# Edge traffic beside a mixer: indices copied by ScalarE, a buffer of sums for every tile of a round, two banks for the edge products

### What is the reference?

```python
xn = _layernorm(x, axis=-1)
x = x + L0_gnn(xn, edge_index=[src, dst]) + L0_mix(xn[None])

def L0_gnn(x, W1, b1, W2, b2, edge_index):
    dst, nbr = edge_index[0], edge_index[1]
    agg = segment_sum(x[nbr], dst, num_segments=n)
    cnt = segment_sum(ones, dst, num_segments=n)
    mean = agg / maximum(cnt, 1.0)[:, None]
    return x @ W1.T + b1 + mean @ W2.T + b2

def L0_mix(x):                      # DEPTH = 4, float32
    for i in range(DEPTH):
        h = _layernorm(x, ln1_g[i], ln1_b[i])
        x = x + _linear_attn(h, Wq[i], Wk[i], Wv[i], Wo[i], bo[i])
        h = _layernorm(x, ln2_g[i], ln2_b[i])
        x = x + (gelu(h @ W1[i] + b1[i]) @ W2[i] + b2[i])
    return x
```

### What does the change do?

ScalarE, no longer VectorE, copies the gather indices of a round, two rounds ahead. VectorE writes the scatter indices to a new buffer `e_target`, from which ScalarE copies them to `e_sidx`; VectorE's wait for the last scatters of an earlier round is gone, and the scatter waits for the copy. The buffers of sums become as many as a round has tiles, and the edge products alternate between two PSUM banks; to free a bank, the keys' projection and the attention share one, with a wait on either side. To make room, two tables of the second layer (`step_src`, `step_rel`, each 128x896 of 4 bytes) are written to DRAM after they are made, and loaded back before the second layer.

```diff
 def mixer0_rounds
-        psT, hid, bank_att, bank_ff, bank_k, bank_q = ps("psT"), ps("hid", 2), ps("att"), ps("ff"), ps("k"), ps("q")
+        psT, hid, bank_att, bank_ff, bank_q = ps("psT"), ps("hid", 2), ps("att_k"), ps("ff"), ps("q")
+        bank_k = bank_att
...
 VectorE body
-                if pair_exists(i + 1):
-                    edges.gather_indices(v, i + 1, 1 - b)
...
 ScalarE body
+                if isinstance(i, int) and i == FIRST:
+                    edges.gather_indices(act, 0, 0)
+                    edges.gather_indices(act, 1, 1)
+                    edges.scatter_indices(act, 0, 0)
...
                     edges.evacuate(act, i, u)
+                if here and pair_exists(i + 2):
+                    edges.gather_indices(act, i + 2, b)
+                if here and pair_exists(i + 1):
+                    edges.scatter_indices(act, i + 1, 1 - b)
...
 TensorE attention(p)
+                if has_qk and (not isinstance(p, int) or p > 3):
+                    pe.wait_ge(s["k_copied"], p - 3)
 TensorE project(p)
+                if has_ff and pair_exists(p + 3):
+                    pe.wait_ge(s["att_added"], p + 4)
...
 def schedule (SyncE; step_src and step_rel are now buffers of this phase)
+            sp.wait_ge(s["listed"], 1)
+            sp.dma_start(G["step_src"], step_src[:]).then_inc(s["table"], 16)
+            sp.wait_ge(s["listed"], 2)
+            sp.dma_start(G["step_rel"], step_rel[:]).then_inc(s["table"], 16)
...
 class EdgeSums
-        self.slots = per // 2 if per > 2 else per
+        self.target = sb("e_target", [EP, 2, per])
-        self.comb = sb("e_comb", [EP, self.slots, D + 1])
-        self.bank = ps("e_bank")
+        self.comb = sb("e_comb", [EP, per, D + 1])
+        self.bank = ps("e_bank", 2)
...
 compare
         if later:
-            for u in (per - 2, per - 1):
-                v.wait_ge(self.stored[u], self.moved(u, p - 2))
-        v.tensor_tensor(self.sidx[:, b, :], self.tmp[:], sources, ALU.add).then_inc(s["e_dup"], 1)
+            v.wait_ge(s["e_taken"], p - 1)
+        v.tensor_tensor(self.target[:, b, :], self.tmp[:], sources, ALU.add).then_inc(s["e_dup"], 1)
...
+    def gather_indices(self, act, p, b):
+        act.copy(self.didx[:, b, :], self.T["dst_all"][:, bass.ds(self.first(p), self.per)]).then_inc(self.s["e_didx"], 1)
+
+    def scatter_indices(self, act, p, b):
+        act.wait_ge(self.s["e_idx"], p + 1)
+        act.copy(self.sidx[:, b, :], self.target[:, b, :]).then_inc(self.s["e_taken"], 1)
...
 scatter
-            self.hold(pool, s["e_idx"], p + 1)
+            self.hold(pool, s["e_taken"], p + 1)
...
 product
-        if not isinstance(p, int) or p or u:
-            pe.wait_ge(s["e_evac"], self.per * p + u)
-        pe.matmul(self.bank[:, 0, 0:D + 1], self.same[:, b, u, :], self.rows[:, u, :], start=True, stop=True
+        if not isinstance(p, int) or p or u > 1:
+            pe.wait_ge(s["e_evac"], self.per * p + u - 1)
+        pe.matmul(self.bank[:, u % 2, 0:D + 1], self.same[:, b, u, :], self.rows[:, u, :], start=True, stop=True
...
 evacuate
-        if u >= self.slots:
-            act.wait_ge(self.stored[u - self.slots], self.moved(u - self.slots, p))
-        elif not isinstance(p, int) or p:
-            act.wait_ge(self.stored[u - self.slots + self.per], self.moved(u - self.slots + self.per, p - 1))
-        act.copy(self.comb[:, u % self.slots, :], self.bank[:, 0, 0:D + 1]).then_inc(s["e_evac"], 1)
+        if not isinstance(p, int) or p:
+            act.wait_ge(self.stored[u], self.moved(u, p - 1))
+        act.copy(self.comb[:, u, :], self.bank[:, u % 2, 0:D + 1]).then_inc(s["e_evac"], 1)
```

More of the change, by code:

```diff
@@ L117, in step @@
                 return steps.enter_context(nc.sbuf_tensor(n, shape, dtype))
-            T = dict(src=step("step_src", [EP, STEP_COLS], I32), rel=step("step_rel", [EP, STEP_COLS]),
-                     nodes=step("nodes", [EP, TP]), nodes_i=step("nodes_i", [EP, TP], I32),
+            T = dict(nodes=step("nodes", [EP, TP]),
                      gathered=G["semaphore"]("sched_gathered"))
@@ L1033, in schedule @@
     gathered = T["gathered"]
-    with phase(nc, "sched", dict(pad=0, load=0, table=0, v=0, ps=0, iota=0, pool=0, steps=0, turned=0)) as (block, s, sb, ps):
+    G["step_src"], G["step_rel"] = G["dram"]("step_src_d", [EP, STEP_COLS], I32), G["dram"]("step_rel_d", [EP, STEP_COLS])
+    with phase(nc, "sched", dict(pad=0, load=0, table=0, v=0, ps=0, iota=0, pool=0, steps=0, turned=0, listed=0)) as (block, s, sb, ps):
         rows = {n: sb(n, [ROWS, ROW_TILES, EP], I32) for n in ("src", "dst")}
@@ L1048, in schedule @@
         tail = sb("tail", [GTILES - ETILES, EP], I32)
+        nodes_i = sb("nodes_i", [EP, TP], I32)
+        step_src, step_rel = sb("step_src", [EP, STEP_COLS], I32), sb("step_rel", [EP, STEP_COLS])
         endp, tp, plain = ps("end", 2), ps("tp", 4), ps("plain", 2)
@@ L1054, in _ @@
             pool.iota(st[:], [[128, STEP_BLOCKS]], base=0, channel_multiplier=1).then_inc(s["iota"], 1)
-            pool.iota(T["nodes_i"][:], [[1, TP]], base=0, channel_multiplier=0).then_inc(s["iota"], 1)
+            pool.iota(nodes_i[:], [[1, TP]], base=0, channel_multiplier=0).then_inc(s["iota"], 1)
             pool.wait_ge(s["table"], 48)
@@ L1081, in _ @@
                 sp.dma_start(dst.rearrange("k p -> p k"), src[:], allow_slow_non_contiguous=True).then_inc(s["table"], 16)
-            sp.wait_ge(s["table"], 80)
+            sp.wait_ge(s["listed"], 1)
+            sp.dma_start(G["step_src"], step_src[:]).then_inc(s["table"], 16)
+            sp.wait_ge(s["listed"], 2)
+            sp.dma_start(G["step_rel"], step_rel[:]).then_inc(s["table"], 16)
+            sp.wait_ge(s["table"], 112)
         @block.vector
@@ L1101, in _ @@
             v.tensor_copy(stf[:], st[:])
-            v.tensor_copy(T["nodes"][:], T["nodes_i"][:])
+            v.tensor_copy(T["nodes"][:], nodes_i[:])
             v.wait_ge(s["load"], 96)
@@ L1137, in _ @@
             v.wait_ge(s["turned"], 2)
[L1138 to L1141, removed]
+            v.tensor_scalar(step_src[:, 0:512], tp[:, 0, :], float(NODES - 1), None, ALU.min)
+            v.tensor_scalar(step_src[:, 512:STEP_COLS], tp[:, 1, 0:STEP_COLS - 512], float(NODES - 1), None, ALU.min
+                            ).then_inc(s["listed"], 1)
+            v.tensor_copy(step_rel[:, 0:512], tp[:, 2, :])
+            v.tensor_copy(step_rel[:, 512:STEP_COLS], tp[:, 3, 0:STEP_COLS - 512]).then_inc(s["listed"], 1)
         @block.tensor
@@ L1359, in sems @@
     def sems(self, per):
-        return dict(e_row=0, e_same=0, e_dup=0, e_idx=0, e_didx=0, e_ones=0, e_mm=0, e_evac=0)
+        return dict(e_row=0, e_same=0, e_dup=0, e_idx=0, e_taken=0, e_didx=0, e_ones=0, e_mm=0, e_evac=0)
     def begin(self, s, sb, ps, per, base, layers, later):
         self.s, self.per, self.base, self.layers, self.later = s, per, base, layers, later
-        self.slots = per // 2 if per > 2 else per
         self.srow = sb("e_srow", [EP, per * EP], I32)
@@ L1393, in ones @@
         v.memset(self.rows[:, :, D:D + 1], 1.0).then_inc(self.s["e_ones"], 1)
[L1395 to L1400, removed]
     def compare(self, v, p, b):
@@ L1450, in scatter @@
         pool.indirect_dma_start(self.acc[u % REPLICAS], bass.IndirectOffsetOnAxis(ap=self.sidx[:, b, u:u + 1], axis=0),
-                                self.comb[:, u % self.slots, :], None, compute_op=ALU.add).then_inc(self.stored[u], 16)
+                                self.comb[:, u, :], None, compute_op=ALU.add).then_inc(self.stored[u], 16)
     def move(self, pool):
@@ L1851, in _ @@
                         sp.dma_start(dst[:], src.rearrange("(a k) p -> a (k p)", a=1)).then_inc(s["steps"], 16)
-                    sp.wait_ge(s["steps"], 32)
+                    sp.dma_start(T["src"][:], G["step_src"]).then_inc(s["steps"], 16)
+                    sp.dma_start(T["rel"][:], G["step_rel"]).then_inc(s["steps"], 16)
+                    sp.wait_ge(s["steps"], 64)
                 @block.vector
@@ L2341, in layer1 @@
         T["n"], T["e"] = (ctx.enter_context(nc.sbuf_tensor("step_" + n, [1, STEP_COLS], I32)) for n in ("n", "e"))
+        T["src"] = ctx.enter_context(nc.sbuf_tensor("step_src", [EP, STEP_COLS], I32))
+        T["rel"] = ctx.enter_context(nc.sbuf_tensor("step_rel", [EP, STEP_COLS], F32))
         L = Layer1(nc, ctx)
```

### What does the profiler show before the change?

How to read it: one execution, slowest core, us unless ns; L and a number is a source line. 1 busy time by engine, 2 the same in 40 slices (tenths; PEclk the granted TensorE clock), 3 DMA queues, 4 the chain that set the end, 5 groups by cost and what they waited for, 6 DMA issues and landing times. The chain is left out here.

```text
span 7076.1 us, 116678 instructions
## 1 busy us (share of the span) xinstructions
PE 5435.8 (77%) x22570; PEld 4028.4 (57%) x22571; DVE 3882.4 (55%) x11957; ACT 2032.0 (29%) x4762; POOL 3876.2 (55%) x3584
## 2 busy tenths in 40 slices
PE   0367899699987999799768989777777437777898
PEld 0256777577766777588655658544444223334556
DVE  3464555455554555444353324677777477777563
ACT  0143444444453444433212321222222110000221
POOL 0345777277755777277630000477777418888542
PEclk9898999899998999899887779888788659999898
DMA  4344666366644665266530001699999715553001
GB/s 142 73 98 87 112 114 111 69 114 112 117 91 86 113 114 110 62 110 110 89 119 19 0 5 63 201 312 312 313 311 309 200 48 166 165 165 105 7 0 41
DMA packets 500043, 866.14 MB, mean 122 GB/s; under 512 B 71357, under 2 KB 346196, under 8 KB 499016
## 3 DMA queue, kind: packets, MB, share of 16 engines
q0 software_dynamic: 222912, 450.13, 30.7%
q1 hardware_dynamic: 277032, 414.86, 18.5%
HBM read 579.51 MB, written 285.27 MB: 122 GB/s over the span
## 5 line engine op out<-in xcount | busy, mean ns | idle before, releaser
L2004 POOL DMA_INDIRECT scores_rows<-kv_d,scores_idx x848 | 833.9, 983 | 1013.1 <-ACT scores_idx L1201 755.9
L1450 POOL DMA_INDIRECT edge_sums<-both_e_comb,both_e_sidx x600 | 956.9, 1595 | 306.5 <-issue 160.1
L2054 PE MATMUL scores_qe_ps<-Q,scores_hotT 125*128 x1696 | 719.6, 515 | 280.3 <-DVE scores_prod L2067 241.3
L1436 POOL DMA_INDIRECT both_e_rows<-xn_d,both_e_didx x600 | 602.3, 1004 | 524.8 <-DVE both_e_didx L1399 289.3
L1243 POOL TENSOR_TENSOR sum_wr<-sum_rows,MK_SC 128x264 f32<-128x264 f32 x848 | 601.8, 720 | 306.1 <-DMA sum_rows<-v_steps_d 213.4
L1256 PE MATMUL sum_sums_ps<-sum_wr,sum_hot 128*125 128x264 f32 x1696 | 551.4, 423 | 159.0 <-POOL sum_wr L1243 97.5
L2054 PEld LDWEIGHTS scores_qe_ps<-Q,scores_hotT 125*128 125x128 f32 x1696 | 323.1, 237 | 488.5 <-issue 471.5
L816 PE MATMUL both_hid_ps<-both_hbT,m_W 128*128 128x250 f32 x2400 | 569.7, 380 | 6.7 <-ACT both_hbT L724 6.6
L838 PE MATMUL both_ff_ps<-m_W,both_gelu 128*125 128x256 f32 x2400 | 567.3, 379 | 0.4
L1478 PE MATMUL both_e_bank_ps<-both_e_rows,both_e_same 128*128 128x257 f32 x1200 | 382.4, 400 | 176.4 <-ACT both_e_comb L1489 174.4
L1256 PEld LDWEIGHTS sum_sums_ps<-sum_wr,sum_hot 128*125 128x125 f32 x1696 | 251.7, 186 | 458.5 <-POOL sum_wr L1243 361.8
(11 more groups left out here) (624 smaller groups left out, 10782.4 us busy)
## 6 DMA issues: line engine op xcount, KB each, us to landing
v_steps_d<-scores_rows SPq DMA_DIRECT2D x212, 528.0 KB
sum_rows<-v_steps_d SPq DMA_DIRECT2D x212, 528.0 KB, 3.5
both_e_srow<-src_tiles SPq DMA_DIRECT2D x75, 512.0 KB, 3.8
both_qin<-q_d SPq DMA_DIRECT2D x75, 250.0 KB
q_d<-both_q SPq DMA_DIRECT2D x75, 250.0 KB
scores_rows<-kv_d,scores_idx POOLq DMA_INDIRECT x848
edge_sums<-e_zero POOLq DMA_DIRECT2D x8, 1606.2 KB, 26.1
kv_d<-proj_kv SPq DMA_DIRECT2D x25, 507.8 KB
```

Source lines behind the costliest of these rows:

```text
L1436: pool.indirect_dma_start(self.rows[:, u, 0:D], None, self.G["xn_d"], bass.IndirectOffsetOnAxis(ap=self.didx[:, b, u:u + 1], axis=0)).then ...
L1450: pool.indirect_dma_start(self.acc[u % REPLICAS], bass.IndirectOffsetOnAxis(ap=self.sidx[:, b, u:u + 1], axis=0), self.comb[:, u % self.sl ...
L2004: pool.indirect_dma_start(rows[:, u, :], None, kv_d, bass.IndirectOffsetOnAxis(ap=idx[:, u // 4, u % 4:u % 4 + 1], axis=0)).then_inc(ring[ ...
L2054: pe.matmul(qe[:, u % 4, 0:D], hotT[:, u % 2, :], tile_of(Q, n[u % 4]), start=True, stop=True).then_inc(s["q_ps"], 1)
```

### How fast was the old version?

| | us |
|---|---|
| median of 3 runs (lowest, highest) | 7091.61 (7086.9, 7094.9) |
| the profiled execution's own time | 7077.8 |
| its span | 7076.1 |
| TensorE busy (matmuls) | 5435.8 (77%) |
| VectorE busy | 3882.4 (55%) |
| ScalarE busy | 2032.0 (29%) |
| GpSimd busy | 3876.2 (55%) |

### What was expected?

GpSimd was taken to pace the rounds of eight, with neither engine full in the rounds of six. The sum 7091.6 - 24 - 45 - 5 + 8 gave about 7025 us, range 6960 to 7075.

### Faster or slower?

About level: a run takes 0.28% more time than it did.

The changed kernel takes 7105.73 us (median of 7 runs, 7095.9 to 7123.75), the kernel before 7088.4 us in the 7 runs beside them (7074.55 to 7094.9). The ratio is 1.0028, with a 95% interval of 1.0015 to 1.0042: slower by 0.28%, some 20 us. The profiled execution after took 7095.9 us, its span is 7094.2 us; it is the fastest of the seven, so a stage read from it may flatter the kernel by some 10 us.

What follows compares the result with a forecast made beforehand.

Steps and rivals of the forecast that it cites:

- the steady rounds of eight stay near 27 us: Mixer's rounds of eight tiles: GpSimd sets the pace, ScalarE's 912.5 us wait lies mostly off the path, so no gain.
- the way to a slower end: Transfers crowd scatters: 75 rounds wait 1 us more each, rounds of six gain nothing; about 7150 us, slower 0.08.
- 24 us at the layers' ends: Ends of layers with rounds of eight: drain loses some 5 us, TensorE's tail ends earlier; 8 us a layer.
- 45 us in the rounds of six: Rounds of six: neither engine full at 23.0 us a round, held buffers cost 1.8 us each; 5 more in drain.
- 8 us for the tables: Step tables: two writes and two reads cost some 8 us, estimated from 3.8 us for a 512 KB transfer.

### Why was the prediction wrong?

The forecast was 7025 us, 66 us under the 7091.6 it started from; the kernel became some 20 us slower (7105.73 against 7088.4 us, 1.0028 [1.0015, 1.0042]). **Two parts of the change cost time that its one gain does not make up for, and the largest gain that was forecast did not exist.** A second bank in the rounds of two, put alone into the kernel before, made it slower by 0.23% [0.13, 0.32]: these rounds went from 307.3 to 332.7 us, and to 335.6 in the changed kernel. The two tables sent through DRAM, again alone, cost 0.28%, 0.39% and, with the room in SBUF kept, 0.28%; the kernel before against itself gave 0.9998. Against these two stands a gain of 22.5 us at the ends of the three layers with rounds of eight, but the steady part of these layers lost 22.6 us, of which the tables' path alone shows 9 to 20. An estimate from these numbers: 16 us for the bank and 20 for the tables, less 22.5, plus the 3 to 14 us that the tables do not show, is 16 to 27 us, where 20 was measured.

This account is not closed. In the changed kernel, one bank put back in the rounds of two shortened them by 20.7 us in the trace, and the time was still 1.0023 of before; with everything in these rounds put back it was 1.0029 [1.0016, 1.0041]. That is about what the tables cost alone, but then the bank's 0.23% should show between these two runs and the changed kernel, and it does not. Both costs are shown alone; that their effects add up is not shown, and single profiles scatter by up to 14 us in stages that a run left alone.

*That the steady rounds of eight stay near 27 us, since GpSimd paces them:* right, a little off in size. A layer's first scatter to its last was 669.5 us on average and is 677.1, which is 26.9 and 27.2 us a round (199 scatters apart, eight to a round). ScalarE's waits for scatters fell from 912.5 to 650.5 us, and GpSimd's idle time before scatters rose from 306.5 to 319.2. Halving the rows of a scatter, which shortens GpSimd's instruction from 1601 to 1452 ns, took 104 us out of this stage: GpSimd is what these rounds wait for. The 0.3 us a round, 22.6 us in all, is a small part of the 1 us a round that the prediction named as the way to a slower end; the other half of that way, rounds of six that gain nothing, came true. Part of the 22.6 us is the tables': with their path alone the three steady parts together were 9 to 20 us longer than in the kernel before, and 15 to 25 us longer than in its repetition. But that lay mostly in the first layer. In the second and third the tables alone took 666 to 674 us, and the changed kernel, with the three others that share its rounds of eight, 673 to 683. What GpSimd stands for has changed too: the prediction named the landing of the scatter two tiles before, which the change leaves alone, but waits for landings fell all the same, from 122.4 to 97.6 us, while those put down to TensorE's products rose from 11.3 to 57.4.

*24 us at the layers' ends, 5 us a layer from a shorter drain and 3 from TensorE's tail:* right in size, wrong in half of the mechanism. From the last scatter of a layer to the next layer's first gather it was 97.5, 98.7 and 95.0 us and is 91.7, 90.8 and 86.2: 22.5 us. The drain gave nothing: from the last gather to the last scatter it was 21.7, 21.5 and 20.5 us and is 20.0, 21.2 and 22.7. TensorE's tail gave it all, and that the sum came out near 24 is luck. The drain had been read from two scatters taken for a layer's last two, 4.66 us apart; a third lies between them, at 1273.43 us, so the spacing was about half of that.

*45 us in the rounds of six, "neither engine is full", with 5 more in their drain:* this step failed, the largest term of the sum. The 23.0 us a round came from a stretch that ran 49 us past the end of the rounds. Cut at their end, TensorE is busy 285.93 of 304.30 us at full clock, GpSimd with its issues for 287.6, and a round is 20.3 us, before and after: there was next to nothing for the buffers to free. ScalarE waited for scatters there 7.8 us in all, and the stage gained 1.8 us.

*The rounds of two:* they had no term in the sum at all, and they hold the largest change of any stage in the profile, 28.3 us (some 24 between the means of all traces with one bank and with two). Before, TensorE waited for ScalarE to empty the one bank, 21 times and never over 3.0 us, and the gather of the second tile used that time. With two banks it does the first product at once and then stands for the second tile's rows, whose gather lies in GpSimd's queue behind a scatter that itself waits for ScalarE: 20 waits, 73.0 us, up to 7.0 us each. After a wait of 6.45 us eight matmuls of the projection took 3.62 us, where 1.99 is usual, and the granted clock was 0.63 in that stretch. The Trainium skill says the same in "TensorE: Matmul & The Clock Gate", section "HAM oscillation — how this bites in real kernels": short bursts of matmuls with waits on a DMA between them fall back to the half-rate clock each time. The trace agrees: clock 0.79 in this stage, where it was 0.87, and the same 834 matmuls busy 216.77 us instead of 203.74. With the two gathers of a round issued ahead of its two scatters, and nothing else different from the changed kernel, the stage took 284.7 us and the kernel 7059.37, 0.9962 [0.9948, 0.9976] of before. That run shows the cause of the long waits: the order on GpSimd, which the single bank had hidden. Whether that order would also pay with one bank was not run.

*8 us for the tables:* mis-sized; alone they cost 20 to 28 us (0.28 to 0.39%). The transfers themselves are about as short as was thought, 3 us of waiting ahead of the mixer and 1 us in the second layer. Most of the rest appears as longer rounds of eight (2400.7 to 2404.8 us, where three traces without the tables have 2381.8 to 2396.2), by a mechanism that no run here isolates.

*The range and the chances:* the range reached up to 7075 us and gave slower 8%. It was as narrow as if the terms were known, while its largest one rested on a single stretch whose borders had not been checked against the stage's.

### What carries over to other kernels?

Before a wait is taken from an engine, look at what the other queues do during it: a second bank let TensorE run up to a gather that stood behind a scatter, and it took a new place for the gather in the queue to make the kernel faster than before (0.9962). A figure per round is read from two like instructions in successive rounds (20.3 us here), not from a stretch whose end may lie outside the stage (23.0 us). Room made by sending a table through DRAM had a price here that its own transfers didn't show; run that part alone before counting on it.

### What did the runs show of the hardware?

Two tables of 448 KB, written once and read once, made the kernel 20 to 28 us slower, while the waits that can be tied to these transfers come to some 4 us; the rounds of eight between, which touch neither table, took 2400.7 to 2404.8 us instead of 2381.8 to 2396.2. An accumulating scatter of half the rows held GpSimd only 9% less: 1452 ns for 64 rows of 257 floats, where 128 rows took 1601. Gathers of 128 rows landed 3.4 to 6.5 us after their start in the rounds of two, with a median of 4.3. And a single wait of TensorE of 6.45 us cost a further 2.3 us behind it, at a granted clock of 0.63: the next 16 matmuls took 5.8 us to the following transpose, where the round before took 3.6.
